# A cross-attention and feed-forward kernel: scores and value sums as tiles of the array in plain fp32, probabilities transposed by VectorE, x loaded once, new orders

## The edit

Scores, sums over values and the transposes of the probabilities are done another way, K and V and Q lose their extra copies, x is loaded once, and the orders of all five engines are new. A unit is now (batch, j, u), one key head with its four query heads. Scores of four units are one step of 16 matmuls in plain fp32, each on 32 rows of the array, with four banks and one set of them. VectorE transposes each 32x32 block of a unit's probabilities in one instruction; since blocks stay where they are, the sum over values is 64 matmuls of 32 rows and 32 columns for each group of four units, with copies of V that are shifted by 32, 64 and 96 partitions with six DMAs. The warm-up has 48 transposes in place of 24.

```diff
-AHEAD = 3
-UNITS = tuple((b, j, g) for b, j in GROUPS for g in range(G))
+UNITS = tuple((b, j, u) for b, j in GROUPS for u in range(U4))
-N_WARM = 24
+N_WARM = 48
 SP_STEPS = (
-    ("load_raw", 0), ("load_x", 0), ("load_raw", 1), ("load_raw", 2), ("load_raw", 3), ("load_raw", 4),
-    ("load_raw", 5), ("load_raw", 6), ("load_x", 1), ("load_raw", 7), ("load_raw", 9), ("load_raw", 8),
+    ("load_x", 0), ("load_raw", 0), ("load_raw", 1), ("load_raw", 2), ("load_raw", 3), ("load_x", 1),
+    ("load_raw", 4), ("load_raw", 5), ("load_raw", 6), ("load_raw", 7), ("load_raw", 9), ("load_raw", 8),
...
 PE_STEPS = (
...
+    ("q_steps", 0, 2, 5, 6), ("q_steps", 0, 1, 7, 8), ("q_steps", 0, 2, 6, 8), ("q_steps", 0, 3, 4, 8),
+    ("scores", 0), ("q_steps", 1, 0, 0, 2), ("q_steps", 1, 1, 0, 2), ("q_steps", 1, 0, 2, 4),
+    ("q_steps", 1, 1, 2, 3), ("q_steps", 1, 0, 4, 7), ("q_steps", 1, 1, 3, 5), ("q_steps", 1, 0, 7, 8),
+    ("q_steps", 1, 1, 5, 8), ("q_steps", 1, 2, 0, 2), ("scores", 1), ("q_steps", 1, 2, 2, 5),
+    ("q_steps", 1, 3, 0, 1), ("q_steps", 1, 2, 5, 6), ("q_steps", 1, 3, 1, 3), ("attend", 0),
+    ("q_steps", 1, 2, 6, 7), ("q_steps", 1, 3, 3, 4), ("q_steps", 1, 2, 7, 8), ("q_steps", 1, 3, 4, 8),
+    ("scores", 2), ("project", 0, 0, 0, 1), ("attend", 1), ("project", 0, 1, 0, 1), ("project", 0, 0, 1, 2),
+    ("project", 0, 1, 1, 2), ("project", 0, 0, 2, 3), ("project", 0, 1, 2, 3), ("scores", 3),
+    ("project", 0, 1, 3, 4), ("project", 0, 0, 3, 4), ("attend", 2), ("project", 1, 0, 0, 3),
+    ("project", 1, 1, 0, 1), ("project", 0, 1, 4, 5), ("project", 1, 1, 1, 2), ("project", 1, 0, 3, 4),
+    ("project", 0, 0, 4, 7), ("project", 0, 1, 5, 6), ("project", 0, 0, 7, 8), ("project", 0, 1, 6, 7),
+    ("project", 1, 1, 2, 3), ("attend", 3), ("project", 1, 1, 3, 4), ("project", 0, 1, 7, 8),
+    ("project", 1, 1, 4, 5), ("project", 1, 0, 4, 5), ("project", 1, 1, 5, 7), ("project", 1, 0, 5, 7),
+    ("transpose_x2", 0), ("project", 1, 0, 7, 8), ("project", 1, 1, 7, 8), ("ffn", 0, 0, 13),
+    ("transpose_x2", 1), ("ffn", 0, 13, 16), ("ffn", 1, 0, 24),)
...
+            def turn_v():
+                sp.wait_ge(v_ready, NB)
+                for t in range(1, U4):
+                    cut = P - t * HD
+                    sp.dma_start(v_turned[0:cut, t - 1, :, :], v_s[P - cut:P, :, :]).then_inc(v_moved, 16)
+                    sp.dma_start(v_turned[cut:P, t - 1, :, :], v_s[0:P - cut, :, :]).then_inc(v_moved, 16)
-            def load_x2(b):
-                sp.wait_ge(q_done, J * G)
-                sp.dma_start(x2[b][:, :], x[b * P:(b + 1) * P, :]).then_inc(x2_loaded[b], 16)
...
             def inv_std(i):
-                b = i % NB
-                pool.wait_ge(ln_var, i + 1)
-                pool.tensor_tensor(ve[:, :], mv[b][:, 1:2], eps_s[:, :], ALU.add).then_inc(ln_ve, 1)
                 pool.wait_ge(ln_ve, i + 1)
-                pool.tensor_tensor(rstd[b][:, :], ve[:, :], minus_half[:, :], ALU.pow).then_inc(ln_rstd, 1)
-                pool.wait_ge(ln_rstd, i + 1)
-                pool.tensor_scalar((rstd_q if i < NB else rstd_inh)[b][:, :], rstd[b][:, :],
-                                   SOFTMAX_SCALE if i < NB else INHIBIT, None, ALU.mult).then_inc(ln_scale, 1)
+                pool.tensor_tensor(rstd[i % NB][:, :], ve[i % NB][:, :], minus_half[:, :],
+                                   ALU.pow).then_inc(ln_rstd, 1)
...
             def k_out(j):
                 act.wait_ge(kv_done, j + 1)
-                for u in range(U4):
-                    rows = slice(u * HD, (u + 1) * HD)
-                    act.activation(k_block(u, j, HI), k_bank[j][rows, 0:TOK].rearrange("p (b k) -> p b k", b=NB),
-                                   ACT.Identity, bias=cols_s[rows, C_BK + j:C_BK + j + 1]).then_inc(k_hi, 1)
+                act.activation(k_s[:, j, :], k_bank[j][:, 0:TOK], ACT.Identity,
+                               bias=cols_s[:, C_BK + j:C_BK + j + 1]).then_inc(k_ready, 1)
             def q_out(j, g):
-                act.activation(qy[:, j, g, :, :], q_bank[j][g][:, 0:TOK].unsqueeze(1).broadcast_to([P, 2, TOK]),
-                               ACT.Identity, bias=bq_d[:, m:m + 1]).then_inc(q_hi, 1)
+                act.activation(q_s[:, j, g, HI, :], q_bank[j][g][:, 0:TOK], ACT.Identity,
+                               bias=bq_d[:, m:m + 1]).then_inc(q_ready, 1)
...
...
+            def turn_p(n):
+                dve.wait_ge(prob_ready, n + 1)
+                wait(dve, pv_done, n // U4 - 1)
+                dve.transpose(pt[n // U4 % 2][:, n % U4, :, :], pr[n % PR][:, :, :]).then_inc(pt_ready, 1)
...
             def q_steps(j, g, k0, k1):
                 for k in range(k0, k1):
-                    if k == 0 and j == 0:
-                        pe.wait_ge(xt_ready, 2 * NB)
-                    wait_split(pe, RAW_CHUNKS.index(("wq", j, k // 2)), part=k % 2)
+                    pe.wait_ge(raw_hi, nth(ACT_STEPS, "split_hi", chunk))
                     for w_part, x_part in TERMS:
+                        if j == 0 and k % 4 == 0 and w_part == HI:
+                            pe.wait_ge(xt_hi if x_part == HI else xt_ready, xt_half)
+                        if w_part == LO:
+                            wait_split(pe, chunk, part=k % 2)
...
-            def scores(n):
-                b, j, g = UNITS[n]
-                wait(pe, exp_done, n - AHEAD + 1)
-                for tile in range(2):
-                    for k_p in (HI, LO):
-                        last = pe.matmul(score[n % AHEAD][:, tile * 2 * P:(tile + 1) * 2 * P],
-                                         qy[:, j, g, tile, b * P:(b + 1) * P],
-                                         kpk[j][:, b, tile, k_p, :, :].rearrange("p s k -> p (s k)"),
-                                         start=k_p == HI, stop=k_p == LO)
+            def scores(grp):
+                b, j = GROUPS[grp]
+                for g in range(G):
+                    pe.wait_ge(q_ready, q_count(j, g))
+                    for u in range(U4):
+                        rows = slice(u * HD, (u + 1) * HD)
+                        if g == 0 and grp == 0:
+                            pe.wait_ge(*((k_ready, u + 1) if u < J else (v_ready, u - J + 1)))
+                        elif g == 0:
+                            pe.wait_ge(exp_done, U4 * (grp - 1) + u + 1)
+                        last = pe.matmul(score[u][:, g * P:(g + 1) * P],
+                                         q_s[rows, j, g, HI, b * P:(b + 1) * P],
+                                         k_s[rows, j, b * P:(b + 1) * P], start=True, stop=True)
                 last.then_inc(qk_done, 1)
-            def transpose_p(n):
-                pe.wait_ge(prob_ready, n + 1)
-                for u in range(U4):
-                    last = pe.transpose(prob_t[n % 2][:, u * P:(u + 1) * P], pr[n % PR][:, u, :], ident[:, :])
...
             def attend(grp):
-                for u in range(U4):
-                    head = j * U4 + u
-                    last = pe.matmul(y_bank[u * HD:(u + 1) * HD, :], v_s[:, b, head * HD:(head + 1) * HD],
-                                     pt[grp % 2][:, u, :, :].rearrange("p g q -> p (g q)"), start=True, stop=True)
-                last.then_inc(pv_done, 1)
+                pe.wait_ge(pt_ready, U4 * (grp + 1))
+                for r in range(2):
+                    if r == 1:
+                        pe.wait_ge(pv_half, grp + 1)
+                    for t in range(U4):
+                        for h in range(2):
+                            i = 2 * h + r
+                            rows = slice(i * HD, (i + 1) * HD)
+                            keys = (i + t) % U4 * HD
+                            for u in range(U4):
+                                cols = slice((j * U4 + u) * HD, (j * U4 + u + 1) * HD)
+                                v_rows = v_s[rows, b, cols] if t == 0 else v_turned[rows, t - 1, b, cols]
+                                y_tile = y_banks[u * HD:(u + 1) * HD, h, 0:2 * P].rearrange("p (g q) -> p g q", g=G)
+                                last = pe.matmul(y_tile[:, :, r * HD:(r + 1) * HD], v_rows,
+                                                 pt[grp % 2][rows, u, :, keys:keys + HD],
+                                                 start=t == 0, stop=t == U4 - 1)
+                    last.then_inc(pv_half if r == 0 else pv_done, 1)
```

More of the change, by code:

```diff
@@ L135 @@
[L135 to L146, removed]
@@ L222, in attention_ffn @@
     ffn_s = at("ffn_s", [P, KC, D], F16, R_WQ1 + 16 * KB)
-    x2 = [at(f"x2_{b}", [P, D], F32, R_WQ1 + b * 4 * KB) for b in range(NB)]
+    x2 = [at(f"x2_{b}", [P, D], F32, R_X2 + b * 4 * KB) for b in range(NB)]
     xn2 = [at(f"xn2_{b}", [P, D], F32, R_WQ1 + (8 + b * 4) * KB) for b in range(NB)]
@@ L321, in wait_split @@
         wait(engine, raw_lo_dve, max(lo_count(DVE_STEPS, i, part) for i in chunks))
-    def wait_pt(engine, units):
-        by_act = sum(n < units for n in PT_BY_ACT)
-        wait(engine, pt_ready_dve, units - by_act)
```

(136 more changed lines are left out.)

233 lines of the change are left out of this document (94 added, 139 removed).

## What the kernel has to compute

```python
def reference(x, ctx, Wq, bq, Wk, bk, Wv, bv, Wo, bo, kernel, scale):
    # x, ctx: (16, 128, 1024) fp32; 32 query heads and 8 key/value heads of 32; 4 query heads share one key head
    Q = layernorm(x) @ Wq + bq                      # 1024 columns
    K, V = ctx @ Wk + bk, ctx @ Wv + bv             # 256 columns each
    w = softmax(einsum('bhgqd,bhkd->bhgqk', Q, K) / sqrt(32))
    y = einsum('bhgqk,bhkd->bhgqd', w, V).reshape(B, S, 1024)
    x = x + y @ Wo + bo
    h = layernorm(x); h = concat([h[..., :819], -4 * h[..., 819:]])
    return x + scale * (h @ kernel)                 # kernel: 1024x1024 of zeros and ones
```

## Where the time went without the edit

| what | before |
|---|---|
| median of 3 runs | 110.46 us |
| the profiled execution, its own time | 110.56 us |
| its span on the slowest core (the others 106.9 to 108.5) | 108.8 us |
| TensorE matmul busy | 100.8 us, 93% |
| VectorE busy | 79.7 us, 73% |
| ScalarE busy | 62.7 us, 58% |
| GpSimd busy | 56.8 us, 52% |
| normalising one unit on GpSimd | 1.125 us, 16 times |
| granted TensorE clock on that core | 1.000 |
| TensorE busy from 0 to 32 us of the span | 26.7 us |
| TensorE busy from 32 to 100 us of the span | 67.8 us |
| ScalarE busy from 40 to 70 us of the span | 29.0 us |

### Profiler output for the unedited kernel

One profiled execution on the slowest core, in us unless ns is written; L12 is line 12 of the kernel. 1 busy time (PEld: TensorE's weight loads), 2 busy tenths in 40 slices (PEclk: granted clock), 3 DMA queues, 4 the chain that ended last, 5 costly groups with the idle time before them and its releaser, 6 DMA issues.

```text
span 108.8 us, 1930 instructions; the slowest of 8 cores (106.9 to 108.8 us)
## 1 busy us (share of the span) xinstructions
PE 100.8 (93%) x680; PEld 83.6 (77%) x680; DVE 79.7 (73%) x138; ACT 62.7 (58%) x185; POOL 56.8 (52%) x59
## 2 busy tenths in 40 slices
PE   4986987987999999999999999999999999999990
PEld 4975887977999998999968895858866885464470
DVE  0266596799998899999999979799866547557131
ACT  4213764689729998899999999988202030003000
POOL 7803007567735999575999867935990300300000
PEclk9999999999999999999999999999999999999999
DMA  3979989999995269960002999980000000001222
GB/s 95 249 233 305 265 282 386 309 307 319 285 291 208 36 175 205 315 240 6 0 0 74 298 267 261 409 243 1 3 0 0 6 0 0 0 35 62 96 96 96
DMA packets 6233, 17.56 MB, mean 161 GB/s; under 512 B 592, under 2 KB 1104, under 8 KB 6224
## 3 DMA queue, kind: packets, MB, share of 16 engines
q1 hardware_dynamic: 5184, 15.34, 47.4%
q0 software_dynamic: 1040, 2.10, 6.4%
HBM read 15.34 MB, written 1.05 MB: 151 GB/s over the span
## 4 chain that ended last, share of the span: by engine, by line
PE 68%; DVE 11%; DMA 10%; SPq 4%; issue 2%; POOL 2%; DVEq 0%
PE bank L850 21%; PE bank L783 16%; PE bank L882 13%; DMA x_raw<-x 10%; PE bank L805 7%; PE bank L820 7%; SPq L356 4%; PE bank L832 4%; DVE wq_s L568 3%; PE bank L865 2%; DVE kpk L604 1%; DVE st L575 1%; POOL rstd L415 1%; DVE xt L596 1%; DVE qy L631 1%
## 5 line engine op out<-in xcount | busy, mean ns | idle before, releaser
L783 PE MATMUL bank<-xt,wq_s 128*128 128x256 f32 x192 | 24.9, 284 | 1.2 <-DVE xt L596 1.2
L783 PEld LDWEIGHTS bank<-xt,wq_s 128*128 128x128 f32 x192 | 23.7, 191 | 1.4 <-DVE xt L596 1.4
L515 ACT ACTIVATE pr<-bank,nb 128x128 f32<-128x128 f32 x64 | 23.3, 459 | 0.7 <-DVE rsum L646 0.3
L439 POOL TENSOR_TENSOR pr<-pr,rsum 128x512 f32<-128x512 f32 x16 | 17.9, 1125 | 7.4 <-DVE rsum L646 7.4
L515 ACT ACTIVATION_READ_ACCUMULATOR pr<-bank,nb 128x1 f32 x64 | 17.8, 299 | 0.0
L427 POOL TENSOR_TENSOR wq_s<-raw,wq_s 128x512 fp32r<-128x512 f32 x9 | 13.4, 1517 | 6.5 <-ACT wq_s L484 6.5
L850 PE MATMUL bank<-wo_a,qy 128*128 128x512 f32 x60 | 16.0, 401 | 0.0
L882 PE MATMUL bank<-ffn_s,xnt 128*128 128x512 f16 (+2 forms) x80 | 14.4, 337 | 0.0
L484 ACT ACTIVATE kvx_s<-kvx_raw 128x768 fp32r<-128x768 f32 (+2 forms) x9 | 7.0, 774 | 10.0 <-DMA kvx_raw<-kvx 10.0
L850 PEld LDWEIGHTS bank<-wo_a,qy 128*128 128x128 f32 x60 | 10.6, 188 | 2.7 <-issue 0.8
L882 PEld LDWEIGHTS bank<-ffn_s,xnt 128*128 128x128 f16 x80 | 7.1, 98 | 6.8 <-issue 0.8
(11 more groups left out here) (59 smaller groups left out, 159.4 us busy)
## 6 DMA issues: line engine op xcount, KB each, us to landing
raw<-wq SPq DMA_DIRECT2D x8, 512.0 KB, 13.9
raw<-wo SPq DMA_DIRECT2D x8, 512.0 KB, 7.2
kvx_raw<-kvx SPq DMA_DIRECT2D x7, 384.0 KB, 10.1
ffn_s<-ffn_w POOLq DMA_DIRECT2D x1, 2048.0 KB, 14.3
x_raw<-x SPq DMA_DIRECT2D x2, 512.0 KB, 8.3
x<-x SPq DMA_DIRECT2D x2, 512.0 KB, 5.9
out<-x SPq DMA_DIRECT2D x3, 256.0 KB, 2.0
bo_s<-bo SPq DMA_DIRECT2D x1, 512.0 KB, 6.5
```

The source lines that it names most:

```text
L439: pool.tensor_tensor(pr[n % PR][:, :, :], pr[n % PR][:, :, :], rsum[n % 2][:, :].unsqueeze(2).broadcast_to([P, U4, P]), ALU.mult).then_inc ...
L515: last = act.activation(pr[n % PR][:, u, :], score[n % AHEAD][:, u * P:(u + 1) * P], ACT.Exp, bias=nb[n % AHEAD][:, u:u + 1], accum_out=su ...
L783: last = pe.matmul(q_bank[j][g][:, 0:TOK], wq_s[j][:, k // 2, w_part, k % 2, g * P:(g + 1) * P], xt[:, k, x_part, :], start=k == 0 and (w_ ...
```

## On the chip

The kernel now needs 3.7% less time.

The changed kernel takes 0.9627 of the time before, 95% interval 0.9576 to 0.9678: with 110.5 us before that is 106.4 us (105.8 to 106.9), 4.1 us less. Two of its five executions (106.03 and 106.96 us) enter the ratio; in the other three (108.91 to 116.89 us) some cores had a lower clock for part of the time, and the median of all five, 108.91 us, isn't comparable. The profiled execution took 106.96 us, with a span of 104.8 us on its slowest core; the median over the cores went from 107.85 to 103.45 us.

The account below looks back on a forecast made before the run. TensorE was taken as the bound from 25 us on; 6 us off it plus 2 us earlier Q make 8, of which ScalarE's new wait leaves 3 to 4. Expected 106.5 us, between 102.5 and 110.5, faster with 0.75.

Parts of the forecast that it names:

- About 6 us off TensorE: TensorE's attention work: scores, transposes and sums of 24.3 us busy replaced by small matmuls of 18 us.
- 24.3 minus 18 us: TensorE: old scores 10.5, transposes 9.5, sums 4.3 us busy, less new scores and sums for all groups.
- 1.5 us for a group's scores and 3 us for its sums: TensorE's new small tiles per group, if they overlap like the old sums; 18 us in all.
- The feared limit by issue: Rival in the sums: 256 small matmuls limited by issue, 50 ns a pass, 113 us; slower was given 0.18.
- Q should start some 2 us earlier: Front of the kernel: Q starts some 2 us before 25.25 us, through earlier x and fewer GpSimd passes.
- the early x: Front: second load of x starts three chunks earlier, part of the reason for Q some 2 us earlier.
- The new wait is on ScalarE: Between groups: next scores wait for the last exponentials, and ScalarE stands still about 2 us for scores and row maxima.
- 3 to 4 of the 8 us remain: Whole kernel: of 6 us off TensorE and 2 us earlier Q, about 3 to 4 us arrive.
- the last unit near 75 us and the last sum near 78: End of attention: from first scores near 33 us, last sum near 78 us against 81.19 before.
- two projection blocks: Behind the last sum: two output projection blocks fewer, 0.69 us each.
- a dearer sum: End of attention on TensorE: the last sum over values costs 2 us more than before.

Follow-up runs that it names:

- wide sums: Changed kernel with eight 128-row matmuls a group for sums over values, keys mixed: ratio 0.9429, 104.1 us; also with 24 warm-up transposes for 48: ratio 0.9421.

## Looking back

### Why the prediction was right, and where its steps were not

**The outcome.** Forecast 106.5 us, faster; measured 106.4 us. The main cause is that TensorE, the bound before and after, got 4.9 us less to do in the attention. In the chain before, scores took 7.6 us, transposes 7.2 and sums 4.0, together 18.8; now scores take 4.7 and sums 9.2, together 13.9, and no transposes are left. With 64 idle transposes (7.0 us) put back on TensorE alone, the kernel took 112.6 us, 6.2 us more and above the 110.45 us before. That TensorE has almost no gap from 25 us on was read rightly. That the forecast hits to 0.1 us is luck in part: three of its steps were off, and the errors cancel.

**"About 6 us off TensorE", as 24.3 minus 18 us: the right term, both parts mis-sized.** The 24.3 us were busy times of groups that overlap; in the chain the same work was 18.8 us. The estimate for the new work, 1.5 us for a group's scores and 3 us for its sums, was too high: they took 1.1 to 1.4 and 2.3 us, since the small tiles overlap (64 records of 270 ns in 1.12 us). One part is 5.5 us too high and the other 4.1, so 1.4 us of error are left. The feared limit by issue, 50 ns a pass, was 17.5 ns. The price of that rival was also added up wrongly: sums of 26 us in place of four times 3 are 14 us more, which gives about 120 us and not 113.

**"Q should start some 2 us earlier": not borne out.** On the slowest core of before it started at 25.25 us, but the median core began at 24.3; now it begins at 23.8. Even these 0.5 us can't be put down to the early x. With x loaded and transposed as late as before, Q began at 23.7 us, and the kernel took 107.3 us, 1.0 us more with intervals that meet, and the cores at full clock were no slower. Over six other runs of the changed kernel, each with one or two parts edited, the median start of Q lay between 23.4 and 24.3 us, so 0.5 us is no clear difference. The step took the slowest core of one profile for the kernel.

**"The new wait is on ScalarE, and 3 to 4 of the 8 us remain": the number came out, the reason failed.** The prediction had ScalarE stand still for about 2 us between groups, the last unit near 75 us and the last sum near 78. In the changed kernel ScalarE stands still for 0.9 us or less between groups (1.5 us behind row maxima in all), its last exponential ends at 70.9 us on a core at full clock, and the last sum starts at 75.9 us in the median of the cores. TensorE waits for exponentials once, for 0.3 us in the second set of scores, and at every sum the turned units are ready 0.5 us or more before it asks. So the wait that was to take back half of the gain isn't there. The sum of the step doesn't come out either: 3.2 us for the last sum (78 against 81.19) and 1.4 for two projection blocks, less 2 for a dearer sum, are 2.6 us and not 3 to 4. The two projection blocks fewer behind the last sum (10 in place of 12) are there, and that sum is dearer by 1.3 us.

What the runs show in its place: the gain was 4.9 us in the attention and 0.5 us of earlier Q at most, 5.4 and not 8, and some of it is given back by a stall of TensorE in the first sum (0.2 to 0.8 us on five cores) and by the clock behind it (1.5 us on the slowest core of the profile). What is true is that ScalarE's chain is next. With 5.1 us more taken off TensorE (sums over 128 rows, which mix keys) the time fell by 2.2 us only, to 104.1 us; with 4.2 us added on ScalarE it rose by 3.4 us to 109.7 us.

**What the prediction didn't speak of: the longer warm-up.** With 24 transposes in place of 48, the rest as changed, the kernel took 110.1 and 111.7 us, as much as before the change. So without the longer warm-up the gain would have been lost, though not by a cold start: Q began no later than with 48 (23.5 us in the median of the cores against 23.8). The loss is a stall of 0.9 to 3.1 us in the first small-tile sum on seven cores, and half clock behind it on six. With 24 and the sums over 128 rows there was no stall, and no loss shows (ratio 0.9421, with 48 0.9429). The longer warm-up takes no work off any chain; it keeps the gain of the attention from being lost.

### What to carry to other kernels

When two chains are within 2 us of each other, work taken off the bound pays only down to the second chain: measure its distance at each hand-over (here it went down to 0.3 us at the scores and 0.5 us at the sums) before counting on more. Size removed work by its length in the chain, not by busy times of overlapping groups, and take start times over all cores. When a part is put back to see what it was worth, look in the trace for where the difference arises: here the time rose by 1.0 us, and not in that part. Small tiles of the array pay where they replace transposes and evictions, but they multiply instructions: look for idle stretches with no releaser and for the granted clock behind them, and try other counts of instructions ahead of them.

### What the runs showed of the hardware that wasn't expected

**A stall at a fixed place in TensorE's instruction stream, which ends behind a packet of instructions.** In the changed kernel it comes 9 records into the second half of the first sum, 73 records into that sum (64 + 9), on core 3:

```profile
47.22 1.12 PE bank L783 x64
48.34 0.04 issue
48.38 0.42 PE bank L783 x9
48.80 0.53 issue
49.33 1.07 PE bank L783 x55
50.40 4.21 PE bank L737 x21
```

With 24 warm-up transposes fewer ahead it comes after 64 + 33 = 97 records, 24 later; with 16 transposes more ahead it comes after 57, 16 earlier. So its place depends on how many instructions went before, not on data. It lasted 0.2 to 0.8 us on five of eight cores with 48 warm-ups and 0.9 to 3.1 us on seven of eight with 24.

The traces show what TensorE waits for. The profile counts packets of the kind "instruction" on queue 8: 5 before, 9 after, 10 with the transposes put back, 6 and 5 with wide sums, as TensorE's records go (680, 1184, 1248, 736, 712). Each has 16384 bytes:

```profile
q8 instruction: 9, 0.15, 0.5%
```

On core 3 the third of them runs from 46.95 to 48.01 us, and the stall ends at 49.33, 1.3 us behind its end. With 24 warm-ups, on core 0, it runs from 49.95 to 50.91 us, and the stall of 3.1 us ends at 52.21, again 1.3 us behind. On all cores with a stall, in four runs, the distance is 1.2 to 1.6 us. On the three cores of the changed kernel with no stall over 0.02 us the packet starts at 46.1 to 46.2 us, on the other five at 47.0 to 47.3. So the stall is a wait for instructions that come late. Why the packet comes late stays open. DMA engines are busy with data then (on core 3 a share of 1.06 from 40 to 45 us and 0.98 from 45 to 50), but a run that takes these transfers away wasn't made. The Trainium skill, "CRC Debugging", section "Comparing the Two Runs", names the sequencers' instruction-refill transfers, on queue 14; the profile of this kernel lists the kind under queues 8 and 14, and the packets that go with the stall are on 8.

**Half clock behind a stall.** On core 3 the clock was 0.50 (1.2 of 2.4 GHz) from 51.0 to 54.4 us, right behind the stall of 0.53 us: 21 matmuls took 4.21 us where core 1 needed 2.70 at full clock, 1.5 us lost. On core 2 a stall of 0.75 us had no such effect, nor had one of 1.05 us on a core with 24 warm-ups, so the stall's length alone doesn't decide it. With wide sums, in both runs, no core's clock fell between 45 and 60 us. The kernel before had it early, on core 5 from 9.9 us on, behind a wait of 1.9 us for a split of the context, and on core 7 from 11.6 us on, behind waits of 2.4 us for the context and 0.9 us for x.

**A VectorE transpose of 128x512 in fp32 costs 682 ns** (16 of them, 10.5 us busy), exactly what the copy of the old transposes out of a bank did (682 ns): VectorE turned for the price of moving. That it turns only blocks of 32 by 32, as the Trainium skill says in "VectorE: DVE Perf Modes", section "The three transpose paths", is why the sums are made of tiles here; the form of the instruction (128x512 out and in) agrees, and no run here turned larger blocks.
